# Second convolution's first channel products formed right behind the expert stage's last scatter, its first Toeplitz rows loaded during that stage

## The diff under test

GpSimd forms the products of heads 0 and 1 of the second convolution before it waits for the variances (`root(2)`), and no longer after. SyncE issues the loads of the first four Toeplitz matrices at the start of `moe(0)`, behind the row loads of tiles 0 and 1 and two stores of x, and ahead of the row load of tile 2; they are no longer issued behind the read-back of x. What is computed stays the same.

```diff
-            def mix(n):
-
+            def first_toeplitz(n):
                 sp.wait_ge(toe_out[n], 16)
                 for u in range(4):
                     toeplitz(n, 0, u)
+
+            def mix(n):
+
                 if n == 0:
+                    first_toeplitz(0)
                     sp.dma_start(GT0, blocks(gate_t)).then_inc(ws_in, 16)
...
-            moe(0, 12, lambda: (stream_out0(2), stream_out0(3)))
+            moe(0, 12, lambda: (stream_out0(2), stream_out0(3), first_toeplitz(1)))
...
                 products(1, 1)
+                if n == 1:
+                    root(2)
                 with pool.Fori(1, MH // 2) as i:
...
             moe(0)
-            root(2)
             mix(1)
```

## The program it belongs to

```python
def _L1_xattn_ref(k, v, q, ssm_kernel, D, head_dim):
    kv = jnp.einsum('bhil,bhjl->bijhl', k_, v_)
    y = jnp.fft.irfft(jnp.fft.rfft(kv, n=fft_size) * jnp.fft.rfft(ssm_kernel, n=fft_size), n=fft_size)[..., :L]
    out = y + kv * D[None, None, None, :, None]
    out = jnp.einsum('bijhl,bhil->bjhl', out, q_)
    ...
x = x + _L0_xattn_ref(_layernorm(x), L0_xattn_k, fside_S2_0, ctx_2048, ctx_2048, 8)
x = x + _L0_ffn_ref(_layernorm(x), ...)      # 16 experts, 2 a token, and a shared expert
x = x + _L1_xattn_ref(ctx_2048, ctx_2048, _layernorm(x), L1_xattn_ssm_kernel, L1_xattn_D, 8)
x = x + _L1_ffn_ref(_layernorm(x), ...)      # attention, then 16 experts, 4 a token
```

## Where the time went without the edit

| | before |
|---|---|
| time, median of 3 | 1421.59 us (1420.95 to 1427.4) |
| the profiled execution's own time | 1426.6 us |
| its span | 1425.0 us |
| TensorE (PE) busy | 1214.4 us, 85% |
| VectorE (DVE) busy | 864.4 us, 61% |
| GpSimd (POOL) busy | 676.5 us, 47% |
| ScalarE (ACT) busy | 513.9 us, 36% |
| mean granted TensorE clock | 0.924 |

### Its profile

One profiled execution on the slowest core, in us unless ns is written; L12 is line 12 of the kernel. 1 busy time (PEld: TensorE's weight loads), 2 busy tenths in 40 slices (PEclk: granted clock), 3 DMA queues, 4 the chain that ended last, 5 costly groups with the idle time before them and its releaser, 6 DMA issues.

```text
span 1425.0 us, 25213 instructions
## 1 busy us (share of the span) xinstructions
PE 1214.4 (85%) x5472; PEld 739.4 (52%) x5473; DVE 864.4 (61%) x3028; ACT 513.9 (36%) x1765; POOL 676.5 (47%) x551
## 2 busy tenths in 40 slices
PE   4996996999289847999999999999999639999992
PEld 2443563666144424566666665566666415555551
DVE  6988443344558847787777777777777323333332
ACT  3000220333110004655555555555556213333331
POOL 5772242455357433455545554555554314545451
PEclk9998888999779969999999999999999759999996
DMA  8346125566844120000000000000000444555557
GB/s 271 109 133 199 47 78 136 86 101 99 226 138 125 46 68 1 5 17 13 18 19 19 19 16 15 19 19 19 19 20 21 157 94 77 87 88 87 89 86 207
DMA packets 100484, 110.27 MB, mean 77 GB/s; under 512 B 9313, under 2 KB 96225, under 8 KB 100193
## 3 DMA queue, kind: packets, MB, share of 16 engines
q1 hardware_dynamic: 77792, 79.54, 18.6%
q0 software_dynamic: 21216, 28.93, 12.5%
q10 hardware_dynamic: 1440, 1.40, 0.5%
HBM read 65.69 MB, written 48.34 MB: 80 GB/s over the span
## 4 chain that ended last, share of the span: by engine, by line
PE 76%; DVE 9%; issue 5%; DMA 4%; ACT 2%; SPq 2%; POOL 1%; DVEq 0%; POOLq 0%; ACTq 0%
PE PS L1073 14%; PE PS L1134 11%; PE PS L940 8%; PE PS L1190 7%; PE PS L1109 7%; PE PS L1167 4%; PE PS L939 4%; PE PS L1157 3%; PE PS L1179 3%; PE PS L1040 3%; PE PS L1143 2%; DVE SCR L1616 2%; PE PS L1065 2%; PE PS L1082 2%; PE PS L1028 2%
## 5 line engine op out<-in xcount | busy, mean ns | idle before, releaser
L654 POOL DMA_INDIRECT stream<-SCR,row_tokens x114 | 176.9, 1552 | 207.9 <-ACT SCR L806 169.6
L1134 PE MATMUL PS<-WREG,SCR 128*128 128x512 f32 x384 | 196.2, 639 | 29.6 <-DVE X L1639 29.0
L1073 PE MATMUL PS<-WREG,SCR 128*128 x472 | 207.6, 562 | 8.9 <-issue 4.7
L819 ACT ACTIVATE SCR<-SCR 128x128 f32<-128x128 f32 x512 | 198.1, 392 | 21.2 <-DVE SCR L1620 21.0
L637 POOL DMA_INDIRECT rows_by_expert<-SCR,POS x96 | 95.1, 990 | 144.8 <-DVE POS L1426 111.2
L693 POOL TENSOR_TENSOR SCR<-SCR 128x512 f32<-128x512 f32 x128 | 136.3, 1086 | 45.2 <-DVE SCR L1630 45.2
L1549 DVE COPY SCR<-PS 128x256 f32<-128x256 f32 (+1 forms) x116 | 49.1, 423 | 177.2 <-PE PS L1082 177.2
L685 POOL TENSOR_TENSOR SCR<-SCR 128x512 f32<-128x512 f32 x64 | 81.4, 1272 | 114.2 <-DVE SCR L1601 113.9
L1616 DVE CUSTOM_DVE_ANT_0 SCR<-PS,SCR 128x128 f32<-128x128 f32 x512 | 117.6, 283 | 14.4 <-PE PS L1157 13.9
L1073 PEld LDWEIGHTS PS<-WREG,SCR 128*128 128x128 f32 x472 | 81.0, 191 | 82.2 <-issue 65.4
L1134 PEld LDWEIGHTS PS<-WREG,SCR 128*128 128x128 f32 x384 | 69.9, 202 | 94.8 <-issue 53.3
(11 more groups left out here) (185 smaller groups left out, 2158.6 us busy)
## 6 DMA issues: line engine op xcount, KB each, us to landing
SCR<-rows_by_expert SPq DMA_DIRECT2D x120, 136.5 KB, 2.1
WREG<-in_w SPq DMA_DIRECT2D x32, 256.0 KB, 3.0
WREG<-in_gu SPq DMA_DIRECT2D x16, 352.0 KB
stream<-zrow SPq DMA_DIRECT2D x2, 2176.0 KB, 12.3
WOR<-toeplitz SPq DMA_DIRECT2D x32, 128.0 KB, 2.1
X<-stream SPq DMA_DIRECT2D x8, 512.0 KB, 7.1
SCR<-stream SPq DMA_DIRECT2D x8, 512.0 KB, 8.0
WREG<-in_w SPq DMA_DIRECT2D x2, 2048.0 KB, 11.2
```

The costliest lines, as they stand in the source:

```text
L654: g.indirect_dma_start(out=acc[n][u][:, :], out_offset=bass.IndirectOffsetOnAxis(ap=ids[u][:], axis=0), in_=yt[u], in_offset=None, compute ...
L819: ins = a.activation(s, s, ACT.Exp, bias=nbias[i % 2][:, par, q:q + 1], scale=HD ** -0.5, accum_out=rs[i % 2][:, par, q:q + 1])
L1073: ins = mm(PS[:, 2 + u, 0:2 * inter], xTt[u][:, k, :], up[:, k, ds(e, 1), :].rearrange("p e j -> p (e j)"), start=(k == 0), stop=(k == 1))
L1134: ins = mm(PS[:, 2 if c in (0, 4) else 3, :], hT[:, k, :], w[:, k, :], start=(k == 0), stop=(k == 1))
```

## A guess before measuring

The prediction took one chain, from the read-back of x through statistics, second root, head 0 and turns to head 1, to set the time before the second convolution's steady loop. Sum: 1421.6 - 10 + 1.5 = 1413 us, range 1408 to 1418.

## Measured

Run time stayed within half a per cent, down by 0.44%.

| | before | after |
|---|---|---|
| time, median of 12 runs each | 1423.29 us | 1416.8 us |
| ratio, 95% interval | | 0.9956 [0.9935, 0.9977] |
| span of the profiled execution | 1425.0 us | 1418.9 us |
| mean granted TensorE clock | 0.924 | 0.924 |

The kernel is faster by 6.5 us, with an interval of 3.3 to 9.3 us (the ratio's bounds times 1423.29).

What follows compares the result with a forecast made beforehand.

Steps and rivals of the forecast that it cites:

- Its mechanism: Before the second convolution's steady loop: head 0's products and matmuls leave the chain, so VectorE goes on normalizing after the root.
- the 10 us that it took for the chain from the read-back of x to head 1: Between last scatter and second convolution's steady loop: 9.5 us less waiting plus up to 1 us more, taken as 10.
- the price set against it: Start of the expert stage: four Toeplitz issues ahead of tile 2's row load delay the path by 1.5 us.
- 9.5 us less, since VectorE needs nothing but the root to go on: Normalization before the second convolution: VectorE goes on at about 393 us instead of 402.48, 9.5 us less.
- Up to 1 us more where TensorE's loop turnaround hides behind the root: First turns before the second convolution: TensorE's loop turnaround may hide behind the second root, gaining up to 1 us.
- 1.5 us of delay at the start of the expert stage: Tile 2's row load has little slack; four Toeplitz issues ahead of it and their data in its queue cost 1.5 us.
- The weights, loaded earlier, hold back the last quarters of x: Read-back of x: weights following 2.8 us earlier delay its last quarters some 8 us; with tile slip of 4, about 1424 us.

## Looking back

### Why the prediction was right, and where its steps missed

The prediction was 1413 us in a range of 1408 to 1418, against 1416.8 measured; it forecast 8.6 us less than the 1421.6 known then, and 6.5 less than the median of 1423.3 came. A gain of over 0.5%, to which it gave 0.64, was not reached by the median, which is 0.44% lower; the class within 0.5% had 0.32. Its mechanism held. Of the 10 us that it took for the chain from the read-back of x to head 1, the traces show 8.1: two sizes in it were wrong, and the price set against it is not shown.

**What made the kernel faster** is the order of GpSimd's work, which took head 0, the first of 16 of the convolution, out of a chain of waits. GpSimd takes the inverse roots of x's variances, first for blocks 0 to 3, then for 4 to 15; VectorE normalizes the blocks with them, and TensorE turns (transposes) each. Before, VectorE stood 10.66 us ahead of normalizing block 4, because TensorE had to finish head 0 before it turned the first blocks, and GpSimd formed head 0's products only behind the roots. With the change that wait is 1.19 us and ends on the second root itself. Counted from the first issue of the read-back of x, block 4 comes at 23.1 us instead of 31.0, head 1 at 32.2 instead of 40.4. With the order alone, the Toeplitz loads left where they were, the kernel had 0.9952 of the time before [0.9931, 0.9973]; with the loads alone moved, 1.0006 [0.9988, 1.0024].

**9.5 us less, since VectorE needs nothing but the root to go on**: the wait itself fell by 9.47 us (10.66 to 1.19), but block 4 came only 7.8 us sooner, as the root came 1.6 us later. The step took GpSimd's early products to be free, done "long before the statistics end". Done they were, but VectorE starts its first addition on x's first quarter 5.9 us behind the first issue, while head 1's products end at 7.55 us, and the addition was held up by them: 2.75 us instead of 1.22. With head 1's products moved away from there it took 1.23 us, and block 4 came at 21.8 us. The trace of before could have raised the question, by laying 7.5 us of products behind the last scatter's landing and seeing x arrive inside them.

**Up to 1 us more where TensorE's loop turnaround hides behind the root**: nothing came, and no run shows such a turnaround. The first turns come in steps of 1.9 us, before (404.46 and 406.36 us) as after (399.00 and 400.90). A step is one of the two instructions that GpSimd needs for half a head's products each, here for head 2; they run beside the first of these blocks, in the changed kernel directly behind the root, and let VectorE through for one block at a time. When head 2's products were held back until all blocks were normalized, the eight blocks took 3.15 us instead of 6.18 and head 1 started 2.7 us sooner.

**1.5 us of delay at the start of the expert stage**, from the four Toeplitz loads ahead of tile 2's row load, was not settled. The four issues took 3.23 us and put tile 2's rows 2.1 us further behind tile 0's, as expected. In the changed kernel's trace, though, TensorE did not wait for these rows: tile 2 was turned 1.1 us later mainly because tile 1's four matmuls took 2.71 us at the lower granted clock (0.50) instead of 1.45. With the order alone changed and the rows issued as early as before, the turn came just as late, 10.1 us behind tile 0's rows. With the loads alone moved TensorE did wait for them, 1.75 us. The whole kernel then lost 0.9 us, in an interval from a gain of 1.7 to a loss of 3.4. The time from tile 0's rows to the read-back varies by up to 3.7 us from kernel to kernel with and without the loads, which hides a term of this size. That a gain of 8.1 us on the chain and 6.5 in all leave 1.6 between them is no evidence for it, as the 8.1 come from one execution of each kernel.

**The weights, loaded earlier, hold back the last quarters of x**, the way to the other side, did not happen: the second, third and fourth additions follow each other in steps of 2.6 us, before (381.28, 383.86, 386.42) and after (385.23, 387.81, 390.38).

The two profiled spans differ by 6.1 us: 2.0 and 0.4 us lost up to the read-back, 8.1 gained from there to head 1, 1.8 gained in head 1, 1.5 lost behind. Nothing ties the 1.8 us to the new order: head 1's first four matmuls took 3.78 us in the one trace of before, at a granted clock of 0.50 (1.2 GHz), and 1.98 after, at 1.00 (2.4 GHz), but also 1.98 at 1.00 with the loads alone moved, where the order is the old one.

### What to carry to other kernels

Work that an engine does behind a wait, and that doesn't need what the wait is for, belongs ahead of it; the gain is what the next engine then waits less, and here the order of two calls was enough. Before moving elementwise work on GpSimd into a hole, look at what VectorE does in those microseconds: an operation there that is held up can stand on the path even where GpSimd's own work doesn't. A step between operations that equals the duration of an instruction on another engine can be a sign that the two exclude each other, and is soon tested by delaying that engine's work.

### What the runs showed of the hardware

GpSimd's multiplication of two operands in SBUF and two of VectorE's operations, the addition of two SBUF operands and the normalization, ran by turns, not side by side. An addition that met it took 2.66 to 2.84 us instead of 1.22. The normalization of a block, with one SBUF operand and two scalars, passed once for each GpSimd instruction of 1.9 us; eight blocks took 3.15 us with none beside them, 5.77 to 6.18 with two, and 9.12 with four.

Not every pair did so. VectorE's weighing in the convolution, which reads one operand from PSUM, was not held up, and neither was its sum behind it, which reads one operand and has all of it in SBUF. Two instructions of the weighing take 2.35 us and two of the sum 2.34 with GpSimd's products beside them; the sum takes 2.34 without them too (408.73). From the changed kernel's timeline of 355 to 425 us, and of VectorE from 404 to 424:

```profile
410.99 2.35 DVE L1370 TENSOR_TENSOR WOR<-PS,SCR 128x1024 f32<-128x1024 f32 x2
...
411.66 3.74 POOL L622 TENSOR_TENSOR SCR<-SCR 128x1024 f32 x2 [10.97 <-PE PS L944]
```

```profile
408.73 2.34 DVE L1374 TENSOR_REDUCE SCR<-WOR 128x1024 f32 x2
...
413.25 2.34 DVE L1374 TENSOR_REDUCE SCR<-WOR 128x1024 f32 x2
```

The Trainium skill's page "SBUF — State Buffer", section "Who interferes with whom", states the rule: GpSimd shares one pair of SBUF ports with VectorE, an instruction holds it to its end, and on VectorE's side operations with two SBUF inputs need it beside a GpSimd instruction that reads SBUF, and `tensor_scalar` where it runs in a mode that uses both ports. These traces agree on the addition, which ended 1.08 us behind GpSimd's last instruction at 381.40 us, and on the PSUM operand's multiplication, which kept its 1.2 us. That the normalization, a `tensor_scalar`, was held up is shown; in which mode it ran is not.
